# Retention visited once per chunk, one ring of PSUM banks, and the first key transposes ahead of the other loads

**Profiler page.** The page is one execution under the profiler, slowest core; times in us unless marked ns, Lnnn a source line. Parts: engine busy times, 40 slices in busy tenths (PEclk is TensorE's granted clock), DMA queues, the critical chain, the costliest instruction groups (busy, mean ns, idle before and its releaser), DMA issues.

```text
span 2787.6 us, 31472 instructions; the slowest of 8 cores (2753.7 to 2787.6 us)
## 1 busy us (share of the span) xinstructions
PE 2696.4 (97%) x13258; PEld 1263.9 (45%) x13512; DVE 407.1 (15%) x610; ACT 427.6 (15%) x636; POOL 128.8 (5%) x245
## 2 busy tenths in 40 slices
PE   7399999999999999999999999999999999999998
PEld 3144444444444444444444444444444444444447
DVE  2267653200000000000001362100000000000006
ACT  2144422110000110000000232101100000000002
POOL 1000000000000000000000000000000000000000
PEclk9699999999999999999999999999999999999999
DMA  9935544554444444444443365544444444444451
GB/s 159 80 63 113 102 87 75 90 90 76 76 76 76 76 76 76 77 77 76 78 78 69 57 117 99 102 78 77 76 76 76 76 76 76 76 76 76 76 91 61
DMA packets 61913, 229.12 MB, mean 82 GB/s; under 512 B 20944, under 2 KB 23760, under 8 KB 41808
## 3 DMA queue, kind: packets, MB, share of 16 engines
q0 software_dynamic: 35344, 206.06, 43.1%
q1 hardware_dynamic: 26432, 21.04, 4.3%
HBM read 420.28 MB, written 8.39 MB: 154 GB/s over the span
## 4 chain that ended last, share of the span: by engine, by line
PE 95%; another core or an unknown queue 2%; DMA 1%; issue 1%; ACT 1%; DVE 0%; DVEq 0%; POOL 0%; ACTq 0%; SPq 0%; POOLq 0%
PE PS L510 71%; PE PS L495 16%; PE PS L456 3%; PE PS L473 1%; PE PS L464 1%; PE PS L596 1%; DMA R<-R 1%; PE PS L486 0%; PE PS L538 0%; PE PS L560 0%; DMA CFS<-cfp 0%; DMA R<-wv 0%; ACT R L966 0%; PE PS L555 0%
## 5 line engine op out<-in xcount | busy, mean ns | idle before, releaser
L510 PE MATMUL PS<-R,PB 128*128 128x512 bf16 (+1 forms) x8910 | 1925.8, 376 | 9.4
L510 PEld LDWEIGHTS PS<-R,PB 128*128 128x128 bf16 x9088 | 889.2, 98 | 1045.2
L495 PE MATMUL PS<-X1T,PB 128*128 128x512 bf16 x2007 | 442.7, 380 | 2.7 <-issue 0.8
L905 ACT ACTIVATE R<-PS,CFS 128x512 bf16<-128x512 f32 x256 | 175.9, 687 | 1577.1 <-PE PS L510 1577.1
L495 PEld LDWEIGHTS PS<-X1T,PB 128*128 128x128 bf16 x2048 | 200.3, 98 | 242.2 <-issue 2.4
L683 DVE SCALAR_TENSOR_TENSOR R<-PS,CFS,X1T 128x512 f32<-128x512 f32 (+1 forms) x40 | 25.7, 644 | 1936.1 <-PE PS L510 1936.1
L897 ACT ACTIVATE TMPA<-PS,CFS 128x512 f32<-128x512 f32 x128 | 87.7, 686 | 302.8 <-PE PS L495 293.8
L677 DVE SCALAR_TENSOR_TENSOR R<-PS,CFS,TMPA 128x512 bf16<-128x512 f32 x128 | 95.8, 750 | 258.0 <-PE PS L495 236.9
L456 PE MATMUL PS<-X1T,PB 128*128 128x512 bf16 x372 | 85.1, 383 | 1.7 <-issue 1.1
L404 POOL DMA_DIRECT2D PB<-h2p x64 | 33.8, 529 | 850.3 <-PE PS L510 850.3
L404 POOL DMA_DIRECT2D PB<-h1p x64 | 33.8, 528 | 795.0 <-PE PS L510 744.0
(11 more groups left out here) (100 smaller groups left out, 594.6 us busy)
## 6 DMA issues: line engine op xcount, KB each, us to landing
PB<-h1p POOLq DMA_DIRECT2D x64, 1024.0 KB, 8.0
PB<-h2p POOLq DMA_DIRECT2D x64, 1024.0 KB, 8.1
PB<-w POOLq DMA_DIRECT2D x64, 512.0 KB, 5.2
PB<-w3p POOLq DMA_DIRECT2D x12, 1024.0 KB, 8.0
R<-xw SPq DMA_DIRECT2D x32, 256.0 KB, 5.6
yT<-R SPq DMA_DIRECT2D x28, 256.0 KB, 2.6
R<-outw POOLq DMA_DIRECT2D x6, 1024.0 KB, 10.7
PB<-wqk POOLq DMA_DIRECT2D x8, 512.0 KB, 33.6
```

The lines of the kernel that those rows point to most:

```text
L495: mm = t.matmul(bank, pb[:, o:o + 128], xs(2 * tb + th, c), start=(c == 0), stop=(c == 7))
L510: mm = t.matmul(bank, pb[:, c * 128:c * 128 + 128], src, start=(c == 0), stop=(c == 31), skip_group_check=True)
L905: s.activation(h1b(ot, th) if kind == "h1" else ub(ot, th), bank, AF.Gelu, scale=cf("s1h" if kind == "h1" else "s2h", ot, 1)).then_inc(don ...
```

**Old kernel.**

- time, median of 3 runs: 2783.32 us (2783.12 to 2787.28)
- profiled execution: time, and span of the slowest core (core 2): 2789.22 us, 2787.6 us
- spans of the other cores: 2753.7 (core 7) to 2778.7 us
- PE busy: 2696.4 us (97%)
- DVE, ACT busy: 407.1, 427.6 us (15% each)
- L510 PE (feed-forward matmuls from h1 on): 1925.8 us, idle before 9.4
- L572 PE (`kvout`): 6.5 us, idle before 46.2, ended by DVE L755 (`kscale`)
- DMA transposes: 15, median 5.2 us from issue to landing

**Reference program.**

```python
# per sequence: x is 2048 x 1024, 16 heads of 64
qkv = x @ Wqkv_w.T + Wqkv_b
q, k, v = split(qkv); k = k * 0.125
g = sigmoid(gamma_raw)                      # one decay per head
state = g * state + outer(v_t, k_t)         # for every token t
y_t = state @ q_t
x = layernorm(x + y @ out_w.T + out_b)
h = silu((x @ w1.T) * s1) * ((x @ w2.T) * s2)
h = gelu((h @ h1.T) * s1h); h = gelu((h @ h2.T) * s2h)
out = layernorm(x + (h @ w3.T) * s3)
```

**Patch.** Each chunk has one visit: `yout` and `kvout` of the chunk before and the `scores` of this one stand together, followed by all of the step's dense tiles. Every dense tile and every retention product takes the next of eight PSUM banks in one ring. The transposed keys have four buffers and are scaled in place; the first four transposes wait for the second half of window 1's x and go out together, ahead of the row loads. GpSimd waits for them before it loads x of window 2 and the output weights, and for the transposes of chunks 12 to 14 before the feed-forward panels. There are fewer buffers for scaled queries and for the state in bf16 (one each in place of two).

```diff
-LEAD = (1, 0, 0, 0)
-FILLS = [[(3, 3), (3, 3), (3, 3), (3, 2)],
...
+LEAD = (2, 0, 0, 0)
+FILLS = [(6, 6, 5, 5), (8, 9, 8, 9), (8, 9, 8, 9), (8, 9, 8, 9)]
...
+    ORDER = list(range(PRE))
+    for w in range(NW):
+        ORDER += range(STEP0[w], STEP0[w] + LEAD[w])
+        d = STEP0[w] + LEAD[w]
+        for cl in range(4):
+            c = 4 * w + cl
+            if c > 0:
+                ORDER += [("y", c - 1, 0), ("y", c - 1, 1), ("kv", c - 1)]
+            ORDER += [("sc", c, i) for i in range(4)]
+            ORDER += range(d, d + FILLS[w][cl])
+            d += FILLS[w][cl]
...
+    BANK = {u: i % 8 for i, u in enumerate(ORDER)}
...
         def ktr(c):
-            o = 30720 + (c % 2) * 1024
-            return R1a[:, o:o + 1024]
+            if c % 4 < 2:
+                return R1a[:, 30720 + c % 4 * 1024:31744 + c % 4 * 1024]
+            return R0a[:, 25600 + (c % 4 - 2) * 1024:26624 + (c % 4 - 2) * 1024]
...
             def keys(c):
-                w, cl = c // 4, c % 4
-                if cl == 0:
+                if c % 4 == 0:
                     for i in range(8):
-                        q.wait_ge(*evac(AT[("qk", w, 8 + i)]))
-                if c >= 2:
-                    q.wait_ge(v_kw, c - 1)
+                        q.wait_ge(*evac(AT[("qk", c // 4, 8 + i)]))
+                if c >= 4:
+                    q.wait_ge(p_kv, c - 3)
                 q.dma_start_transpose(out=ktr(c).rearrange("p (c d) -> p c d", c=8), in_=kchunk(c)
-                                      ).then_inc(d_kt[c % 2], 16)
-
+                                      ).then_inc(d_kt[c % 4], 16)
+
+            q.wait_ge(d_x1[1], 16)
             for w in range(NW):
-                for cl in range(4 if w else 1):
-                    if 4 * w + cl < NCH - 1:
-                        keys(4 * w + cl)
+                for c in range(4 * w, min(4 * w + 4, NCH - 1)):
+                    keys(c)
                 for oc in range(8):
                     if w > 0:
                         q.wait_ge(v_nrm, 8 * (w - 1) + oc + 1)
                     q.dma_start(out=r1(oc), in_=xw[w][:, oc * TW:(oc + 1) * TW]).then_inc(d_xr, 16)
-                if w == 0:
-                    for c in (1, 2, 3):
-                        keys(c)
...
+            for i in range(4):
+                g.wait_ge(d_kt[i], 16)
             load_x(2)
             load_w2(outw, d_ow, "v", 1)
             load_x(3)
             for w in (2, 3):
                 load_w2(wv, d_vw, "op", w - 2)
                 load_w2(outw, d_ow, "v", w)
+            for i in range(3):
+                g.wait_ge(d_kt[i], 64)
             for tb in range(2):
...
             for w in range(NW):
...
                 for cl in range(4):
                     c = 4 * w + cl
                     if c > 0:
-                        yout(c - 1, 1)
+                        yout(c - 1)
                         kvout(c - 1)
-                    scores(c, 0)
-                    na, nb = FILLS[w][cl]
-                    for d in range(d, d + na):
-                        dense(d)
-                    yout(c, 0)
-                    scores(c, 1)
-                    for d in range(d + 1, d + 1 + nb):
+                    scores(c)
+                    for d in range(d, d + FILLS[w][cl]):
                         dense(d)
                     d += 1
...
             def kscale(c):
-                v.wait_ge(d_kt[c % 2], 16 * (c // 2 + 1))
-                if c > 0:
-                    v.wait_ge(p_kv, c)
-                v.tensor_tensor(KTW.rearrange("p (h d) -> p h d", h=16), ktr(c).rearrange("p (h d) -> p h d", h=16),
-                                WUP[:, :, None].broadcast_to((128, 16, 64)), ALU.mult).then_inc(v_kw, 1)
+                v.wait_ge(d_kt[c % 4], 16 * (c // 4 + 1))
+                kt = ktr(c).rearrange("p (h d) -> p h d", h=16)
+                v.tensor_tensor(kt, kt, WUP[:, :, None].broadcast_to((128, 16, 64)), ALU.mult).then_inc(v_kw, 1)
```

More of the change, by code:

```diff
@@ L36 @@
 FIRST_BLOCKS = ((0, 1), (1, 1), (2, 2), (4, 2), (6, 2))
-PRE_BANK = (0, 3, 4, 1, 2, 7, 5, 6)
-STEP_BANK = (0, 1, 2, 7)
 def q_tiles(w):
@@ L73, in tile_order @@
         else:
-            first[-1] -= 1
             tiles += op + u0[:8] + stat + u0[8:24]
@@ L123, in build @@
     AT = {t: d for d, t in enumerate(TILES)}
[L124 to L137, removed]
+    ORDER = list(range(PRE))
[9 more added lines that the diff above has]
+            d += FILLS[w][cl]
+    ORDER += [("y", NCH - 1, 0), ("y", NCH - 1, 1)]
+    ORDER += range(AFTER, TAIL)
+    BANK = {u: i % 8 for i, u in enumerate(ORDER)}
+    TAIL_BANK = [(len(ORDER) + i) % 8 for i in range(8)]
+    for d in range(TAIL, NT):
+        BANK[d] = TAIL_BANK[(d - TAIL) % 6]
+    ORDER += range(TAIL, NT)
+    USE = {}
     seen = [0] * 8
-    for b in BANK:
-        USE.append(seen[b])
-        seen[b] += 1
+    for u in ORDER:
+        USE[u] = seen[BANK[u]]
+        seen[BANK[u]] += 1
     PFIRST, PLAST = {}, {}
@@ L180, in build @@
         d_x = [None, None, sem("d_x2"), sem("d_x3")]
-        d_kt = [sem(f"d_kt{i}") for i in range(2)]
+        d_kt = [sem(f"d_kt{i}") for i in range(4)]
         d_wt = [sem(f"d_wt{i}") for i in range(4)]
@@ L185, in build @@
         ev = [sem(f"ev{i}") for i in range(8)]
-        v_tab, v_qt, v_m, v_kw, v_sg, v_st = (
-            sem("v_tab"), sem("v_qt"), sem("v_m"), sem("v_kw"), sem("v_sg"), sem("v_st"))
+        v_tab, v_qt, v_kw, v_sg = sem("v_tab"), sem("v_qt"), sem("v_kw"), sem("v_sg")
         s_sq, v_acc, v_part = sem("s_sq"), sem("v_acc"), sem("v_part")
@@ L192, in build @@
             sem("s_var"), sem("s_endrs"))
-        s_gate, s_tab, s_y, s_sb, s_rb, s_ln, s_rs = (
-            sem("s_gate"), sem("s_tab"), sem("s_y"), sem("s_sb"), sem("s_rb"), sem("s_ln"), sem("s_rs"))
+        s_gate, s_tab, s_sb, s_rb, s_ln, s_rs = (
+            sem("s_gate"), sem("s_tab"), sem("s_sb"), sem("s_rb"), sem("s_ln"), sem("s_rs"))
         def cf(name, i=0, n=None):
@@ L202, in build @@
         R0f, R1f = R0a.bitcast(F32), R1a.bitcast(F32)
-        SC = (PS[3], PS[4])
-        YB, KVB = PS[5], PS[6]
         def qw(w, c, t0=0, n=512):
@@ L222, in vw @@
             return R0a[:, o:o + n]
[L224 to L228, removed]
+        QT = R0a[:, 24576:25600]
         def amat(g, i0=0, n=1024):
@@ L232, in amat @@
             return R0a[:, o:o + n]
-        def sbt(c):
-            o = 29696 + (c % 2) * 2048
-            return R0a[:, o:o + 1024]
+        SBT = R0a[:, 29696:30720]
         SF = R0f[:, 15360:15872]
@@ L332, in tmpa, with evac @@
             return TMPA[:, (j % 2) * 512:(j % 2) * 512 + 512]
-        def evac(d):
-            return ev[BANK[d]], USE[d] + 1
+        def evac(u):
+            return ev[BANK[u]], USE[u] + 1
         def w3_extra(k):
@@ L468, in dense @@
                     if oc == 0:
-                        t.wait_ge(s_y, 8 * (w + 1))
+                        t.wait_ge(*evac(("y", 4 * w + 3, 1)))
                     if oc % 4 == 0 and w < 3:
@@ L527, in last_stat, with scores, yout @@
                     mm.then_inc(p_end, 1)
-            def scores(c, g):
+            def scores(c):
                 w, cl = c // 4, c % 4
[L531 to L534, removed]
+                if cl == 0:
+                    for i in range(8):
                         t.wait_ge(*evac(AT[("qk", w, 8 + i)]))
-                for i in range(4):
[L537 to L549, removed]
+                for g in (0, 1):
+                    for j in (0, 1):
+                        t.wait_ge(ev[BANK[("sc", c, 2 * g + j)]], USE[("sc", c, 2 * g + j)])
+                    for i in range(4):
+                        for j in (0, 1):
+                            mm = t.matmul(PS[BANK[("sc", c, 2 * g + j)]][:, i * 128:i * 128 + 128],
+                                          kchunk(c)[j * 64:j * 64 + 64, (4 * g + i) * 128:(4 * g + i) * 128 + 128],
+                                          qw(w, 4 * g + i, cl * 128, 128)[j * 64:j * 64 + 64, :],
+                                          start=True, stop=True, tile_position=(j * 64, 0))
+                    mm.then_inc(p_sc, 1)
+            def yout(c):
+                w, cl = c // 4, c % 4
+                yb = [PS[BANK[("y", c, g)]] for g in (0, 1)]
+                for g in (0, 1):
+                    t.wait_ge(ev[BANK[("y", c, g)]], USE[("y", c, g)])
+                for i in range(4):
+                    t.wait_ge(*evac(("sc", c, i)))
                 if c > 0:
@@ L552, in yout @@
                     t.wait_ge(s_sb, c)
+                    for pr in range(8):
+                        t.matmul(yb[pr // 4][:, pr % 4 * 128:pr % 4 * 128 + 128], SBT[:, pr * 128:pr * 128 + 128],
+                                 QT[:, pr * 128:pr * 128 + 128], start=(pr % 4 == 0), stop=False,
+                                 skip_group_check=True)
+                for g in (0, 1):
                     for i in range(4):
                         pr = 4 * g + i
[L555 to L563, removed]
```

(129 more changed lines are left out.)

**Predicted.** TensorE was taken to set the time, except where it waits for transposed keys. 2783.3 - 46.2 (waits) - 3.5 (clock) - 2.5 (visits) + 3 (charge) = 2734 us; forecast 2736 us, range 2726 to 2753 us.

**Outcome.** The edit saved 1.2% of the run time.

| | before | after |
|---|---|---|
| time, us | 2783.65 (median of 4 runs) | 2751.05 and 2751.36 |
| ratio of the times | | 0.9881, 95% interval [0.9857, 0.9904] |
| span of the slowest core in the profiled execution, us | 2787.6 | 2749.2 |
| spans of the other cores, us | 2753.7 to 2778.7 | 2743.7 to 2748.6 |

The kernel is faster by 1.2%, about 33 us.

What follows compares the result with a forecast made beforehand.

Steps and rivals of the forecast that it cites:

- The wait for transposed keys bounds the kernel, and cores differ by how long it is: Before the state product (L572), TensorE waits 46.2 us on the slowest core, 14.1 us on the best; both slowest-core waits vanish.
- Transposes are slow in company and quick alone: Transposes of chunks 1 and 2 were late with DMA engines busy; two issued into idle queues went through quickly.
- The 20 GB/s that the prediction named: Rate the always busy DMA engines moved while the transposes of chunks 1 and 2 were late.
- The slow clock behind the wait gives 3 to 4 us back: TensorE ran at clock 0.50 for about 4 us after the long wait, 0.87 after the short; 3 to 4 us back.
- One visit in place of two saves 2 to 3 us: In each chunk, one visit replaces two and saves a seam of about 0.16 us, 2 to 3 us in all.
- 3 us for the held loads, the wait for eight key tiles and VectorE's stricter order: Charge of 3 us against the gain; held loads, 4 MB, need 24 us, wanted 30 us or more after the transposes.
- The base of the sum: The sum starts from 2783.3 us and subtracts the slowest core's 46.2 us wait.
- seam: Cost of a second visit in each chunk, about 0.16 us, saved by having one visit.

**Why the direction was right and the forecast 15 us too low.**

The main cause of the gain is that the DMA transposes of the keys are no longer in flight together with GpSimd's large loads. With only the transposes, their buffers and the order of the loads changed in the kernel before, the time fell from 2783 to 2740.2 us (ratio 0.9850), more than with the whole change (0.9881). The one visit per chunk and the ring of banks, as they were put in, took back 9 us of it by the ratios. With one dense tile moved ahead of the visit they took back nothing, but won nothing either (2739.7 us, ratio 0.9846): the 5 us that a single visit saves went mostly into 3.8 us of new waits.

Point by point:

- *The wait for transposed keys bounds the kernel, and cores differ by how long it is.* Right. The slowest core lost 46.2 us before the state products and the best 14.1 us; after the change no core waits there, and the cores' spans, which had differed by 34 us, differ by 5.5 us.
- *Transposes are slow in company and quick alone.* Right, with a narrower condition than was forecast. The 20 GB/s that the prediction named are the lowest stretch; in the 30 us from 95 us on the slowest core's DMA engines moved 85, 41 and 20 GB/s in turn. Chunk 1's transpose, which waits for no buffer, went out at about 70 us behind the row loads of x and took 58.6 us before; with the rows ahead of it in the same way, but GpSimd's loads held, it took 8.0 us, so neither its place nor the number of buffers made it slow. Three transposes issued beside the feed-forward panels took 18.6 us in the median, and the same three ahead of the panels 3.9 us. But company alone does not make the long wait of window 0. With the holds removed and the four transposes still ahead of the row loads, three of them landed within 7 us, no core waited for keys there, and the time was 2762.8 us; with the rows back ahead and the holds kept, it was 2751.8 us. Either part keeps the long wait away. The wait of 14 to 46 us needed both: transposes that went out behind the rows, from 70.5 us on (slowest core), while GpSimd issued the output weights and the next x (69.7 to 78.9 us). In window 3 the transposes can't start earlier than the last key tile, and there only the hold on the panels helps.
- *The slow clock behind the wait gives 3 to 4 us back.* Right where it was looked at, though no run measured the gain by itself: from 85 to 160 us core 2 was at the lower level, 0.50, for part of two stretches of 25 us before (means of 0.61 and 0.50), and at 1.00 in all three of them after. On core 3 part of this was lost again: behind the new waits of 3.7 us the granted clock was 0.96 and 0.90 from 110 to 160 us, and 0.96 and 0.97 from 185 to 235 us.
- *One visit in place of two saves 2 to 3 us.* Mis-sized, on the good side. On core 7 the step from one visit to the next took 16.07 us around eight dense tiles before, and 10.55 us around five after; with 1.727 us for a dense tile that leaves 2.25 us of retention per chunk before and 1.91 us after, so 0.34 us in each of 15 chunks, 5 us. The 0.16 us that had been read as a seam was only part of what a second visit costs.
- *3 us for the held loads, the wait for eight key tiles and VectorE's stricter order.* This is the step that failed. The held loads cost nothing: TensorE shows no wait for held x, output weights or panels in any run with the holds. The waits at the scores (1.8 us) and for VectorE's evictions of v tiles (2.0 us) came to 3.8 us. What was missed is ScalarE's order. Its first statistics of a window need the last output tile, and the new step lengths put that tile behind the next visit. ScalarE stood still for up to 10.3 us, the copies of y queued behind the statistics, and TensorE waited 7.3 us for the y bank, on every core. With nine tiles in the first step of windows 1 and 2 in place of eight, and eight in the third in place of nine, that wait went to zero and the time from 2751 to 2739.7 us, ratio 0.9846. Moving ScalarE's statistics instead took the wait away too, but put 4.3 us of it on the statistics tile (2746.1 us). So the charge should have been 11 us of waits, and on the slowest core about 5 us of clock: an estimate from the shortfalls of 0.04, 0.10, 0.04 and 0.03 over 25 us each on core 3. Core 2, with the same waits and a clock of 1.00 throughout, spanned 5.5 us less.
- *The base of the sum.* The sum took the 46.2 us of a profiled execution, which took 2789.2 us, from a median of 2783.3 us. The difference, 5.9 us, was counted as gain; that the slowest core of a typical execution lost less to the wait is the likely reason, but those executions have no trace. On one and the same core the sum closes: core 2 went from 2787.6 to 2743.7 us, 43.9 us less, against 46.2 of wait, about 4 of clock and 5 of visits gained and 11 of waits given back, which makes 44.

The sum (2783.3 less 46.2 of wait, 3.5 of clock and 2.5 of visits, plus 3) gave 2734 us, the forecast was 2736 us and the time 2751 us. The 17 us above the sum are the 8 us of waits not charged, the 6 us of the base and about 5 us of clock, with 2.5 us of visits on the other side. The range of 2726 to 2753 us held by 2 us, and not because the wait that used it up had been foreseen.

What stays open is a stop of TensorE of 8.36 us on one core without the holds, ahead of which the profile shows no releaser (a late packet of the instruction queue is the likely reading), and which of GpSimd's loads (x, output weights, panels) slows a transpose how much; window 3 shows it for the panels alone.

**What to carry to other kernels.**

Keep a DMA transpose that something waits for clear of large loads: send it first, and hold the loads until it has landed, since an issuing engine that waits costs nothing as long as the loads keep their slack (59.6 us of waiting on GpSimd here). When two visits to a side computation are merged into one, write down for each in-order engine which of its waits now stands behind the visit: here one dense tile on the wrong side of it cost about 10 us (7.3 us of them in the wait itself), more than the 5 us that the merging saved. And take the wait that is to vanish from an execution whose time is the time it is taken from.

**What the runs showed of the hardware.**

Transposes are not slow by themselves: the median from issue to landing was 3.4 us for the eight from 60 to 135 us in the changed kernel, 256 KB each, four from one queue one after another. With loads of GpSimd's queue in flight, two took 58.6 and 43.6 us in the kernel before, and with the holds removed one took 27.6 us in window 0 and three took 18.6 us in the median beside the panels. In the first of these cases the loads did not take the engines' time. From 115 to 125 us on core 2 the packets of SyncE's queue, the transposes', had 117% of the 16 engines' time and those of GpSimd's queue 5%, and 20 GB/s were moved. Worked out from shares and counts, a packet of the transposes took 0.65 us there in the mean (287 packets), and 0.03 us from 64 to 72 us on core 3 of the changed kernel (3954 packets at 98%). Beside the panels it was the other way round: from 262 to 276 us on core 6 GpSimd's queue had 85% and SyncE's 25%. Why a packet takes so long no run shows.

The Trainium skill (Advanced Engine Details and Errata, "X-Bar Transpose (TRN2)") says that transposes are as fast as regular transfers. The trace agrees, nearly, for transposes that run alone (3.9 us to landing from 254 to 285 us in the changed kernel, against 3.5 us for row loads of the same size), and not for those beside GpSimd's loads.
